# Feed-forward of a two-attention block: the lead of the first products, the copies of a group's sums, and the order of the last two tiles' sums

### What does this kernel compute?

```python
h = jnp.square(jax.nn.relu(jnp.einsum('bsd,fd->bsf', x, W_fc)))     # 512 -> 2048
y = jnp.einsum('bsf,df->bsd', h, W_proj)                            # 2048 -> 512
def step(mem, _):
    reset = spike_fn(mem - 1.0)
    mem_new = 0.9 * mem + y - reset * 1.0
    return mem_new, spike_fn(mem_new - 1.0)
_, spks = jax.lax.scan(step, jnp.zeros_like(y), None, length=5)
return jnp.sum(spks, axis=0) / 5                                    # added to the residual x
```

### What was edited?

`AHEAD` goes from 2 to 3: TensorE does `hidden(n)` and then `project(n - 3)`. In the last group, the second tile's sums are added three further blocks later (`LAG`), and the high and low parts there get six places of 256 columns instead of three, in the same memory. The copies of group 0's sums each wait for their own tile. The comparisons of the last two tiles are put in another order: four of tile 6, then by turns, then three of tile 7.

```diff
-    AHEAD = 2
+    AHEAD, LAG = 3, 3
...
+        def h_place(n):
+            w = tokens(n)[1]
+            at = w * (n // HS % 2) if n // FB == len(GROUPS) - 1 else 0
+            return h_s[:, n % HS, :, at:at + w]
+
+        def h_before(n):
+            return n - HS if n < ALL - FB + HS else n - 2 * HS
...
             def hidden_high(n):
                 w = tokens(n)[1]
                 act.wait_ge(sq_ok, n + 1)
-                if n >= HS:
-                    act.wait_ge(y_part, n - HS + 1)
-                act.activation(h_s[:, n % HS, 0, 0:w], sq[:, n % AS, 0:w], ACT.Copy).then_inc(h_hi, 1)
+                reached(act, y_part, h_before(n) + 1)
+                act.activation(h_place(n)[:, 0], sq[:, n % AS, 0:w], ACT.Copy).then_inc(h_hi, 1)
...
                 if n == FB + AHEAD - 1:
-                    act.wait_ge(y_part, FB)
                     for t, k in zip(GROUPS[0], BANKS[0]):
+                        if t == GROUPS[0][-1]:
+                            act.wait_ge(y_part, FB)
+                        else:
+                            act.wait_ge(y_tile, t + 1)
                         act.activation(y_sb[:, t, :], y_ps[k], ACT.Copy).then_inc(y_out, 1)
...
-            q = OPS * LAST_TILES[0]
-            for k in range(OPS):
-                for j, t in enumerate(LAST_TILES):
-                    if k == 0 and j == 0:
-                        dve.wait_ge(last_first, 1)
-                    elif k == 0:
-                        dve.wait_ge(y_part, ALL)
-                    dve.wait_ge(spike, q - 1)
-                    neuron(t, k, y_ps[BANKS[-1][j]], acc[:, 1 + j, :]).then_inc(spike, 1)
-                    q += 1
-            for j in range(len(LAST_TILES)):
-                dve.wait_ge(spike, q - 1 + j)
-                dve.sem_inc(done, 1)
+            def last(j):
+                k = op[j]
+                if k == 0:
+                    dve.wait_ge(*((last_first, 1), (y_part, ALL))[j])
+                else:
+                    dve.wait_ge(spike, first + before[j] + 1)
+                neuron(LAST_TILES[j], k, y_ps[BANKS[-1][j]], acc[:, 1 + j, :]).then_inc(spike, 1)
...
+            last(0)
+            last(0)
+            last(0)
+            last(0)
+            last(1)
+            last(0)
+            last(1)
+            last(0)
+            last(1)
+            dve.wait_ge(spike, first + before[0] + 1)
+            dve.sem_inc(done, 1)
+            last(1)
+            last(1)
+            last(1)
+            dve.wait_ge(spike, first + before[1] + 1)
+            dve.sem_inc(done, 1)
...
-            def project(n):
+            def project(n, banks):
                 group, f = n // FB, n % FB
                 pe.wait_ge(h_lo, n + 1)
...
-                for k, bank in enumerate(BANKS[group]):
+                for bank in banks:
+                    k = BANKS[group].index(bank)
...
-                    if n == ALL - 1 and k == 0:
+                    if bank == BANKS[group][-1]:
+                        mm.then_inc(y_part, 1)
+                    elif n == FB - 1:
+                        mm.then_inc(y_tile, 1)
+                    elif n == ALL - 1:
                         mm.then_inc(last_first, 1)
-                mm.then_inc(y_part, 1)
...
-            for n in range(ALL + AHEAD):
+            for n in range(ALL + AHEAD + LAG):
                 if n < ALL:
                     hidden(n)
                 if n == EARLY:
                     so.pe_turn(pe, range(HALF, TT))
-                if n >= AHEAD:
-                    project(n - AHEAD)
+                if AHEAD <= n < ALL - FB + AHEAD:
+                    project(n - AHEAD, BANKS[(n - AHEAD) // FB])
+                elif ALL - FB + AHEAD <= n < ALL + AHEAD:
+                    project(n - AHEAD, BANKS[-1][:1])
+                if n >= ALL - FB + AHEAD + LAG:
+                    project(n - AHEAD - LAG, BANKS[-1][1:])
```

More of the change, by code:

```diff
@@ L969, in attention_and_feed_forward @@
                                               sem("f_stored"))
-        last_first = sem("f_last_first")
+        last_first, y_tile = sem("f_last_first"), sem("f_y_tile")
         block = ctx.enter_context(nc.Block())
@@ L1294, in hidden_low @@
                 dve.wait_ge(h_hi, n + 1)
-                dve.tensor_tensor(h_s[:, n % HS, 1, 0:w], sq[:, n % AS, 0:w], h_s[:, n % HS, 0, 0:w].bitcast(F32),
+                dve.tensor_tensor(h_place(n)[:, 1], sq[:, n % AS, 0:w], h_place(n)[:, 0].bitcast(F32),
                                   ALU.subtract).then_inc(h_lo, 1)
@@ L1377, in _ @@
                 spikes(q)
-            q = OPS * LAST_TILES[0]
-            for k in range(OPS):
-                for j, t in enumerate(LAST_TILES):
-                    if k == 0 and j == 0:
-                        dve.wait_ge(last_first, 1)
-                    elif k == 0:
-                        dve.wait_ge(y_part, ALL)
-                    dve.wait_ge(spike, q - 1)
-                    neuron(t, k, y_ps[BANKS[-1][j]], acc[:, 1 + j, :]).then_inc(spike, 1)
-                    q += 1
-            for j in range(len(LAST_TILES)):
-                dve.wait_ge(spike, q - 1 + j)
-                dve.sem_inc(done, 1)
+            first = OPS * LAST_TILES[0]
+            op = [0, 0]
+            sent = [0]
+            def last(j):
[5 more added lines that the diff above has]
+                neuron(LAST_TILES[j], k, y_ps[BANKS[-1][j]], acc[:, 1 + j, :]).then_inc(spike, 1)
+                before[j] = sent[0]
+                sent[0] += 1
+                op[j] += 1
+            before = [0, 0]
+            last(0)
[14 more added lines that the diff above has]
+            dve.sem_inc(done, 1)
         @block.tensor
@@ L1509, in project @@
                 if f == 0 and group:
-                    pe.wait_ge(y_out, BANKS[group][-1] + 1)
-                for k, bank in enumerate(BANKS[group]):
+                    pe.wait_ge(y_out, banks[-1] + 1)
+                for bank in banks:
+                    k = BANKS[group].index(bank)
                     for m, (a, b) in enumerate(((0, 0), (1, 0), (0, 1))):
-                        mm = pe.matmul(y_ps[bank], h_s[:, n % HS, a, k * P:(k + 1) * P],
+                        mm = pe.matmul(y_ps[bank], h_place(n)[:, a, k * P:(k + 1) * P],
                                        place_of(load_of(n))[:, b, D:2 * D],
                                        start=(f == 0 and m == 0), stop=(f == FB - 1 and m == 2))
-                    if n == ALL - 1 and k == 0:
+                    if bank == BANKS[group][-1]:
[3 more added lines that the diff above has]
+                    elif n == ALL - 1:
                         mm.then_inc(last_first, 1)
-                mm.then_inc(y_part, 1)
             cross_out(range(TT - 2))
```

### What does the profiler show before the change?

How to read it: one execution, slowest core, us unless ns; L and a number is a source line. 1 busy time by engine, 2 the same in 40 slices (tenths; PEclk the granted TensorE clock), 3 DMA queues, 4 the chain that set the end, 5 groups by cost and what they waited for, 6 DMA issues and landing times. The chain is left out here.

```text
span 1887.1 us, 65530 instructions
## 1 busy us (share of the span) xinstructions
PE 1840.6 (98%) x28992; PEld 1585.5 (84%) x28992; DVE 1116.1 (59%) x1353; ACT 833.3 (44%) x1031; POOL 884.9 (47%) x830
## 2 busy tenths in 40 slices
PE   6999999999999999999999999999999989999998
PEld 3979898989898989898888888888888867777887
DVE  4475656566565656574747484848483757473265
ACT  4444444444444545454545353535353524343322
POOL 0192727363636454545555454636363754344111
PEclk9999999999999999999999999999999999999999
DMA  5200202020202010110102020202020231122110
GB/s 214 86 4 3 78 3 77 3 77 3 77 6 74 13 68 29 51 46 34 60 21 74 6 78 3 78 2 78 2 78 2 69 129 46 24 91 89 45 56 23
DMA packets 40202, 94.53 MB, mean 50 GB/s; under 512 B 18688, under 2 KB 20224, under 8 KB 39936
## 3 DMA queue, kind: packets, MB, share of 16 engines
q1 hardware_dynamic: 39936, 90.26, 13.5%
HBM read 81.99 MB, written 6.16 MB: 47 GB/s over the span
## 5 line engine op out<-in xcount | busy, mean ns | idle before, releaser
L416 POOL TENSOR_TENSOR fold<-fold,prob 128x256 f32<-128x256 f32 (+1 forms) x704 | 705.9, 1003 | 55.2
L98 PE MATMUL ring<-y_parts,w_keep 128*128 128x402 f32 (+1 forms) x3072 | 607.4, 351 | 1.4 <-PEq L173 1.4
L98 PE MATMUL ring<-wv_s,y_parts 128*128 128x512 f32 (+1 forms) x2496 | 596.2, 396 | 0.0
L98 PEld LDWEIGHTS ring<-y_parts,w_keep 128*128 128x128 f32 x3072 | 551.3, 188 | 17.1 <-issue 3.5
L98 PEld LDWEIGHTS ring<-wv_s,y_parts 128*128 128x128 f32 (+1 forms) x2496 | 453.8, 184 | 112.6
L410 POOL TENSOR_TENSOR fold<-prob 128x256 f32<-128x256 f32 x64 | 68.4, 1069 | 697.4 <-ACT prob L453 697.4
L430 ACT ACTIVATE k_sb<-ring 128x402 f32<-128x402 f32 (+1 forms) x256 | 129.4, 505 | 372.4 <-PE ring L98 372.4
L570 DVE TENSOR_TENSOR prob<-prob,peak_rows 128x1024 f32<-128x1024 f32 (+1 forms) x192 | 278.0, 1500 | 12.1 <-ACT peak_rows L449 12.1
L443 ACT ACTIVATE prob<-s_ps 128x1536 f32<-128x1536 f32 (+1 forms) x128 | 199.9, 1561 | 128.0 <-PE s_ps L693 128.0
L453 ACT ACTIVATE prob<-prob 128x1024 f32<-128x1024 f32 (+1 forms) x192 | 207.5, 1123 | 3.2 <-DVE prob L570 1.2
L547 DVE TENSOR_TENSOR fold<-prob 128x512 f32<-128x512 f32 x64 | 51.9, 811 | 228.2 <-ACT prob L443 228.2
(11 more groups left out here) (191 smaller groups left out, 1487.1 us busy)
## 6 DMA issues: line engine op xcount, KB each, us to landing
y_raw<-yT SPq DMA_DIRECT2D x48, 804.0 KB, 6.2
y_raw<-yT SPq DMA_DIRECT2D x16, 792.0 KB, 9.9
f_raw<-w_ffn SPq DMA_DIRECT2D x22, 512.0 KB, 3.3
p_x<-x SPq DMA_DIRECT2D x2, 1024.0 KB, 7.4
q_scratch<-p_x SPq DMA_DIRECT2D x4, 512.0 KB, 2.7
q_sb<-q_scratch SPq DMA_DIRECT2D x16, 128.0 KB, 8.5
x_sb<-x SPq DMA_DIRECT2D x4, 512.0 KB, 7.5
aw_raw<-y_raw SPq DMA_DIRECT2D x8, 256.0 KB, 3.7
```

Of the source, the lines that this page charges most:

```text
L98: mm = pe.matmul(out, left(a, c), right(b, c), start=(c == 0 and n == 0), stop=(c == DC - 1 and n == 2))
L416: pool.tensor_tensor(acc[0:m], acc[0:m], prob[0:m, i, t, :], ALU.add).then_inc(sum_step, 1)
```

### How fast was the old version?

| what | value |
|---|---|
| time, median of 3 | 1891.07 us |
| time of the profiled execution | 1889.2 us |
| its span | 1887.1 us |
| TensorE (PE) busy | 1840.6 us, 98% |
| VectorE (DVE) busy | 1116.1 us, 59% |
| ScalarE (ACT) busy | 833.3 us, 44% |
| GpSimd (POOL) busy | 884.9 us, 47% |
| PE idle behind `hidden_low` (L1295), in the feed-forward | 4.7 us in 2 waits, the longer 2.8 us |
| a block of group 0 in the chain: `hidden` and `project` | 2.77 us each, as a rule |
| a block of group 1 or 2 in the chain: `hidden` and `project` | 1.44 and 1.39 us, as a rule |
| the chain's last steps | PE L1513 1873.53 to 1877.82, DVE 1877.84 to 1884.51 |

### Faster or slower?

New time over old: 0.9953, so close to no change.

The kernel after takes 1882.36 us, the median of six runs (1880.48 to 1882.63), against 1890.84 us before (six runs, 1889.41 to 1892.41): 8.5 us less, a ratio of 0.9953 with a 95% interval of 0.9940 to 0.9965. The forecast was 1885.8 us, within 1883.8 to 1888.0.

The account below looks back on a forecast made before the run. The prediction took TensorE to bound the feed-forward, with only idle time, slow clock and tail to win. Its terms, 3.2 + 0.35 + 0.2 + 1.5 = 5.25 us, gave 1885.8 us, range 1883.8 to 1888.0.

Parts of the forecast that it names:

- The start: First products: hidden(3) waits for its weights' low part, starts only 0.3 to 0.4 us before the old wait ends; 0.35 us won.
- Group 1: Feed-forward's group 1: one more block of lead removes TensorE's 1.91 us wait and slow steps behind it; 3.2 us won.
- the copies and the drained blocks: Feed-forward: earlier copies of group 0's sums and the drained last blocks give 0.2 us at most.
- The 0.5 us wait that was thought to remain: Group 1: the following low part, also held up by GpSimd, may leave TensorE waiting 0.5 us.
- Group 1's slow clock: Two steps behind group 1's wait, 2.03 and 2.56 us at granted clock 0.86, return to usual; 1.8 us.
- The tail: Behind the last matmul: four of tile 6's comparisons hidden, eight remain, 5.2 instead of 6.7 us; 1.5 us won.
- The way to the slower side: Last group's weight reload: comparisons stuck behind GpSimd stop TensorE three times, 11 us, about 1896.5 us; slower by over 0.2%: 0.03.

### Why was the prediction right in its way and too small in its size?

The main cause of the measured 8.5 us is the third block of lead of the first products: with the lead alone changed the kernel took 1883.68 us against 1890.53 us, 6.9 us less (the whole change by the same median of before: 8.2 us). It fills two waits of TensorE, of 2.83 and 1.91 us, for a low part that VectorE makes late under GpSimd's subtractions. The rest is the tail.

- **The start, forecast 0.35 us: this step failed.** TensorE waited 2.83 us there before project(0), and the change puts hidden(3) into that time. The prediction took the first of GpSimd's two subtractions from 1698.66 us to be that of hidden(3)'s weights, so that hidden(3) could begin only shortly before the old wait ended, and left the slow clock in place. It was the single subtraction before that, from 1692.31 to 1695.00 us: three blocks' weights are made ahead of the loop, and those of block 3 right behind the first relu. After the change hidden(3) ran from 1700.34 to 1703.30 us, the idle time fell from 2.83 us to 0.08 us, and project(0) took 3.04 us and not 4.35. From the start of hidden(0) until hidden(3) and project(0) are done the time fell from 21.0 to 17.0 us: 4.0 us, and 5.5 us against a second trace of before, in which the clock stayed at its lower level (1.2 GHz) for all of project(0). With TensorE's first eight projects put back to a lead of two, project(0) behind hidden(2), the kernel took 1887.05 us, 4.7 us more than after. With the weights of group 0 made one step later, TensorE did wait 2.51 us for those of hidden(3), and the same part of the run took 3.2 us more than after in the one trace. That kernel's median was 1883.60 us, only 1.2 us more than after: that hidden(3) then waits is shown, what this costs in most runs is not. The 3.7 us between 0.35 and 4.0 are the whole miss, and more than the 3.4 us by which the forecast time was off.
- **Group 1, forecast 3.2 us: right in size, in part by luck.** This was a wait of 1.91 us and slow steps behind it for 1.8 us, less a wait of 0.5 us that would remain. With the 0.2 us that were forecast for the copies and the drained blocks, 3.4 us were expected between the first project and the last matmul; 3.2 us were measured (169.1 to 165.9), and 2.9 us against the second trace of before. The 0.5 us wait that was thought to remain is there, at 0.42 us. The earlier copies gave nothing that shows: with the lead alone, the copies waiting as before, this part took 165.8 us. With a lead of two in the middle of group 1 alone, 2.7 to 3.0 us came back in that stretch, and the kernel took 1885.64 us, 3.3 us more than after.
- **Group 1's slow clock as a term of 1.8 us: right in the sum, not as a cause.** The kernel before showed 2.03 and 2.56 us behind its 1.91 us wait once, and 1.67 and 1.57 us with another wait of 1.02 us once; from the end of hidden(25) to the end of project(25) this made 10.7 and 10.4 us. The next low part was late anyway, so the clock took hardly any time of its own (0.3 us between these two traces). The luck is that slow steps and second wait cost nearly the same.
- **The tail, forecast 1.5 us: right.** Eight comparisons and additions instead of eleven stand behind the last matmul, as forecast, and from there to the end of the span it is 7.9 us and not 9.3, 1.4 us less. (The forecast's own terms, five operations at 0.6 us and three at 0.7, add up to 5.1 us and not to its 5.2; the eight took 5.25 us, from 1872.40 to 1877.65.) With the lead alone it stayed at 9.3 us, so this part is the work of the later sums of the last tile and of the new order of the comparisons, which were not tried apart.
- **The way to the slower side did not come.** It was that comparisons get stuck behind GpSimd where the last group's weights are loaded again, and stop TensorE three times. That group had no wait for a low part in the trace of after, nor in those of the other changed kernels. (Three such stops, 11 us on top of 1885.8 us, would have given 1896.8 us and not the 1896.5 us that was written.)

Two things that the Trainium skill states bear on this. Its page "SBUF — State Buffer", section "SBUF: two separate sides", says that VectorE and GpSimd share a pair of ports that one instruction holds to its end, and that a VectorE instruction with two inputs in SBUF is among those that contend for it with a GpSimd instruction that reads SBUF. The trace of the kernel before agrees: the low part with both inputs in SBUF took 2.58 us under a GpSimd subtraction and 0.42 us without, while the square, which has one input in PSUM, took 0.42 us in the middle of such a subtraction. Its page "TensorE: Matmul & The Clock Gate", Part 1, says that the number of matmuls that run at the lower clock differs between runs of the same kernel. The runs agree: 4.35 and 5.49 us for the same project(0) in two traces of the kernel before.

### What carries over to other kernels?

When a fixed order of instructions is to be changed, go back along the semaphore counts from the instruction that moves to the one that feeds it: here that step was missed, and a term of 4.0 us was forecast as 0.35 us. How many blocks' weights are made ahead of the loop decided whether the wait was filled or only moved: with them one step later TensorE waited 2.51 us for the weights in place of 2.83 us for the low part. An engine that waits loses the wait and, in some executions, slow steps behind it; count the latter in full only where the next step would have had its input in time. A lead that bridges a late partner (here VectorE) pays once for each place where the partner is late, so count those places in the chain before the change is made: here there were two.

### What did the hardware show that had not been expected?

- A wait of TensorE of 1.9 us at the same place had a lower clock behind it in two of four traces (two of before, two of the kernel with a lead of two in the middle of group 1), and none in the others. Each kernel showed both.
- Behind the 2.8 us wait of the start the clock was lower each time, but for unequal times: project(0) took 4.35 us in one trace and 5.49 us in two, at a granted clock of 0.50 in these.
- One GpSimd subtraction of 2.69 us cost VectorE 2.1 us: four normalizations, which touch only SBUF, took 3.99 us with it beside them and 1.92 us when it was moved away. Ready earlier, VectorE then made its first low part ahead of the next subtractions, in 0.68 us and not 2.83. The earlier start of hidden(2) gave back 0.8 of the 4 us that making the weights later was expected to cost.
